# The self attention's maxima turned into rows at step 5 of 16 instead of step 9

### What is the reference?

```python
scores = jnp.einsum('bhqd,bhkd->bhqk', q, k) * scale
causal = jnp.triu(jnp.ones((S, S), bool), k=1)
scores = jnp.where(causal, -jnp.inf, scores)
attn = jax.nn.softmax(scores, axis=-1)
out = jnp.einsum('bhqk,bhkd->bhqd', attn, v)
```

### What was edited?

`TAIL` becomes 15 for the self attention also. `step_of[k]` goes from k - 11 to k - 15 and `EARLY` from 11 to 15. Piece 15 of the next unit and the split then stand at step 0, pieces 0 to 2 of the unit after next at steps 1 to 3, the turn at step 4 (the fifth), and pieces 3 to 14 at steps 4 to 15. ScalarE's `copy_max` goes from step 8 to step 4 and `send_max` from step 9 to step 5. The loads' places and the buffers stay. The cross attention is the same as before.

```diff
     NP = len(pieces)
     SLOTS = NP + 1
-    TAIL = 11 if causal else 15
+    TAIL = 15
     KT = 3 if causal else 6
     step_of = [STEPS - TAIL + (k - NP) * STEPS / NP for k in range(NP)]
     EARLY = sum(s < 0 for s in step_of)
```

### What did one profiled run look like?

How to read it: one execution, slowest core, us unless ns; L and a number is a source line. 1 busy time by engine, 2 the same in 40 slices (tenths; PEclk the granted TensorE clock), 3 DMA queues, 4 the chain that set the end, 5 groups by cost and what they waited for, 6 DMA issues and landing times. The chain is left out here.

```text
span 3083.4 us, 58524 instructions
## 1 busy us (share of the span) xinstructions
PE 2679.9 (87%) x14782; PEld 1368.5 (44%) x14783; DVE 1808.3 (59%) x3880; ACT 1441.9 (47%) x2927; POOL 589.0 (19%) x815
## 2 busy tenths in 40 slices
PE   7995999999999999999958968888634499999996
PEld 4663233333333333333315534444333467777775
DVE  4664988888878787878816645666423522222221
ACT  2332377777767676767742325665511022222221
POOL 2445000000000000000004441111022433333332
PEclk9998799999999999999979988999866699999998
DMA  6776654545554545454114656777444311121123
GB/s 205 224 224 159 69 61 62 61 62 61 62 62 61 62 62 62 61 62 61 19 55 160 202 125 124 132 133 138 95 153 150 98 31 32 31 33 31 31 33 73
DMA packets 496392, 279.26 MB, mean 91 GB/s; under 512 B 308992, under 2 KB 462480, under 8 KB 495984
## 3 DMA queue, kind: packets, MB, share of 16 engines
q1 hardware_dynamic: 465664, 235.90, 39.9%
q0 software_dynamic: 16192, 30.16, 5.1%
q10 hardware_dynamic: 14320, 10.63, 1.1%
HBM read 176.41 MB, written 103.57 MB: 91 GB/s over the span
## 5 line engine op out<-in xcount | busy, mean ns | idle before, releaser
L718 DVE TENSOR_REDUCE att_cross_neg_max<-att_cross_ps_s 128x1 f32<-128x401 f32 x2048 | 1031.0, 568 | 220.8 <-PE att_cross_ps_s L637 218.5
L793 ACT ACTIVATE att_cross_probs<-att_cross_ps_st 128x512 f32<-128x512 f32 (+1 forms) x1664 | 882.7, 601 | 340.4 <-PE att_cross_ps_st L656 322.5
L637 PE MATMUL att_cross_ps_s<-att_cross_k_pack,att_cross_q_pack 96*128 96x401 bf16 x2048 | 665.6, 348 | 30.0 <-DMA att_cross_q_pack<-q_parts 29.6
L656 PE MATMUL att_cross_ps_st<-att_cross_q_pack,att_cross_k_pack 99*128 99x512 bf16 (+1 forms) x1664 | 641.4, 389 | 34.9 <-issue 28.6
L671 PE MATMUL att_cross_ps_o<-att_cross_probs,att_cross_v_tiles 128*32 128x512 f32 (+1 forms) x3328 | 450.0, 613 | 0.1
L637 PEld LDWEIGHTS att_cross_ps_s<-att_cross_k_pack,att_cross_q_pack 96*128 96x128 bf16 x2048 | 203.1, 99 | 401.1 <-DVE att_cross_neg_max L718 238.1
L718 DVE TENSOR_REDUCE att_self_neg_max<-att_self_ps_s 128x1 f32<-128x128 f32 (+3 forms) x512 | 225.2, 486 | 159.9 <-PE att_self_ps_s L640 156.0
L656 PEld LDWEIGHTS att_cross_ps_st<-att_cross_q_pack,att_cross_k_pack 99*128 99x128 bf16 (+1 forms) x1664 | 165.4, 100 | 338.6 <-ACT att_cross_probs L793 192.8
L793 ACT ACTIVATE att_self_probs<-att_self_ps_st 128x256 f32<-128x256 f32 (+3 forms) x512 | 206.9, 440 | 146.7 <-PE att_self_ps_st L659 137.0
L1790 DVE COPY moe_hiddenT<-moe_ps_h 128x256 f32<-128x256 f32 x142 | 60.3, 424 | 297.0 <-PE moe_ps_h L1693 297.0
L764 POOL CAST att_cross_neg_max_parts<-att_cross_neg_max_merged 128x16 bf16<-128x16 f32 x32 | 6.3, 196 | 1188.9 <-DVE att_cross_neg_max_merged L711 1188.9
(11 more groups left out here) (221 smaller groups left out, 3049.6 us busy)
## 6 DMA issues: line engine op xcount, KB each, us to landing
att_cross_k_pack<-k_parts SPq DMA_DIRECT2D x192, 200.1 KB, 6.8
k_parts<-in_part SPq DMA_DIRECT2D x72, 256.0 KB, 3.1
in_rows<-in_ctx_dram SPq DMA_DIRECT2D x24, 512.0 KB, 4.3
v_rows<-in_v_biased SPq DMA_DIRECT2D x24, 512.0 KB, 2.9
att_cross_q_pack<-q_parts SPq DMA_DIRECT2D x192, 64.0 KB, 7.7
att_cross_v_tiles<-v_rows SPq DMA_DIRECT2D x128, 96.0 KB
att_self_k_pack<-k_parts SPq DMA_DIRECT2D x192, 64.0 KB, 3.6
att_self_q_pack<-q_parts SPq DMA_DIRECT2D x192, 64.0 KB, 3.6
```

Of the source, the lines that this page charges most:

```text
L637: mm = nc.tensor.matmul(ps_s[bank][:, 0:w], qp[v.buf][0:SROWS, j, q * P:(q + 1) * P], kp[v.buf][0:SROWS, j, s:s + w], start=True, stop=not ...
L656: mm = nc.tensor.matmul(ps_st[bank_of_step[s]][0:rows, q0:SEQ], kp[u.buf][0:MROWS, j, t * P:t * P + rows], qp[u.buf][0:MROWS, j, q0:SEQ], ...
L718: nc.vector.tensor_reduce(nmax[v.odd][:, j * QT + q, i:i + 1], ps_s[bank][:, 0:w], AX.X, ALU.max, negate=True).then_inc(s_read, 1)
L793: nc.scalar.activation(pr[0:rows, (u.odd * STEPS + s) % RING, q0:SEQ], ps_st[bank_of_step[s]][0:rows, q0:SEQ], ACT.Exp).then_inc(exp_done, 1)
```

### What were the times without the change?

| | before |
|---|---|
| median of 3 runs | 3095.22 us (3091.45 to 3095.96) |
| profiled execution | 3085.21 us, span 3083.4 us |
| PE, DVE, ACT busy, of the span | 87%, 59%, 47% |
| turns of the self attention (L646), first and last start | 1845.9 and 2205.7 us |
| busy in 1960 to 2040 us: PE, DVE, ACT | 68.91, 48.84, 47.79 us of 80 |
| granted clock in 1960 to 2040 us | 0.98 |

### Did it help?

Change in run time: +1.4%.

| | before | after |
|---|---|---|
| median | 3095.59 us (3091.45 to 3096.05, 4 runs) | 3137.36 us (3132.18 to 3141.97, 4 runs) |
| span of the profiled execution | 3083.4 us | 3140.1 us |
| scores of the self attention (L656), first to last start | 1851.8 to 2216.7 us, 364.9 us | 1857.2 to 2271.7 us, 414.5 us |
| mean granted clock, whole span | 0.928 | 0.919 |

After over before is 1.0137, with a 95% interval of 1.0119 to 1.0156: 42 us slower. In the two profiles the self attention alone is 49.6 us longer.

A forecast was written before the change was run, and what follows sets the result against it. No engine is full in the self attention; waits set its length. To about 3095 us before, the prediction added 61 us over 29 units and took off 4 us for the last units: 3152 us, range 3120 to 3182 us.

The forecast's parts named there:

- the wait for the rows of maxima goes: Self attention, start of a unit: rows get four more steps to land, removing TensorE's 37.1 us in 27 waits.
- a loop closes: Self attention: the piece at step 1 awaits packs loaded only after the previous unit's step 3 products; unit about 13.35 us.
- The unit becomes 13.35 us: Self attention: issuing, landing and the way from piece to products set a unit at 8.6 + 3.6 + 1.15 us, against 11.26.
- 8.6 us of issuing: Self attention, SyncE's queue: from the products' start, about 1996.66, to the last q load's issue at 2005.23.
- 3.6 us to landing: Self attention, pack loads: median time to landing, putting the packs in 12.2 us after the products.
- 1.15 us from that piece to the products: Self attention, TensorE: from the piece at step 1 to the products at step 3, 2006.77 to 2007.92.
- TensorE stalls over 3 us at step 1: Self attention, step 1: the stall for the packs is over 3 us, more than the removed wait gives back.
- The old unit is 11.26 us: Self attention: unit before, turn to turn from 2000.40 to 2011.66; about 29 of 32 units lose 2.1 us, 61 us.
- The last units, which load nothing, give back 4 us: End of the self attention: units without loads keep about 1.3 us each, 4 us together.
- 3152 us in all: Whole kernel: predicted time after the change, slower by 1.8%, range 3120 to 3182 us; chance of slower 0.90.
- The other way it could have gone, to 3058 us: Self attention: packs land before step 1, only the 37 us wait for rows goes; chance of faster 0.06.

### Why the change made the kernel slower, and where the prediction's sizes were off

The main cause is that the change makes TensorE need the k and q packs (the copies of k and q from which a unit's scores are made) of the unit after next at step 1 of a unit instead of step 5, for the first of the pieces that give its maxima. Meanwhile SyncE issues their twelve loads as late as before, behind the four V loads that wait for the products at step 3. TensorE now waits for those packs 63.8 us in 30 waits. With the twelve loads issued ahead of the V loads and nothing else altered in the changed kernel, that wait fell to 1.8 us and the time from 3137.36 to 3045.51 us. With the early pieces kept and only the turn put back to its old step the kernel took 3146.35 us: the turn's move is not what costs.

Point by point:

- *With the turn four steps earlier the wait for the rows of maxima goes.* It went: 37.1 us in 27 waits before, no longer in the list of waits after. But the earlier turn was not what it took. With the pieces early and the turn at its old step the wait was 0.4 us in 2 waits, and with the pack loads issued first in the kernel before it was 9.3 us in 20. Why the rows are in sooner in those kernels stays open. With the loads in the new order the earlier turn gained nothing (3045.51 against 3046.40 us). With the change halved (piece at step 3, turn at step 6), the kernel took 3096.51 us (ratio 0.9999 to before).
- *The first piece then waits for the packs, and a loop closes from products over V loads, pack loads and landing to that piece and the next products.* Right, and seen in the trace after: TensorE waits for the packs in 30 units, and SyncE waits for the products at the head of the V loads, 120.3 us against 66.3 us before.
- *The unit becomes 13.35 us, from 8.6 us of issuing, 3.6 us to landing and 1.15 us from that piece to the products.* The mean unit is 13.28 us, but that the sum fits so closely is luck: two of its terms were mis-sized in opposite directions. Over 28 units the time from the last pack load to the piece was 2.97 us, not 3.6; the median landing had fallen from 3.6 to 2.8 us. The way from the piece to the products was 1.76 us on average, not 1.15, as the clock fell in it: in one unit TensorE stalled from 2000.90 to 2003.00 us, and from 2003.60 to 2007.00 us the granted clock was 0.51. The 8.6 us measured 8.60 us. It too was got in a way that need not have worked: the start of the products was worked back by a unit of 11.26 us, while the trace of before has them at 1997.08 us (shown below these points). That gives 8.15 us to the last load at 2005.23 us in that unit; only the mean over the stage is 8.58 us.
- *TensorE stalls over 3 us at step 1.* Too long: 63.8 us in 30 waits are 2.1 us each. The unit is about as long as forecast, but TensorE's matmuls fill 11.13 us of it instead of 10.07 us, at the lower clock, so less is left to waiting.
- *The old unit is 11.26 us, so each of 29 units loses 2.1 us, 61 us in all.* This term was mis-sized: 11.26 us was read off one unit. The mean over 200 us of the same trace is 11.59 us, and the turn's first and last start, 1845.9 and 2205.7 us, give 11.61 us over 31 units. The loss per unit is 13.28 - 11.59 = 1.69 us, and 29 x 1.69 = 49 us, as the two profiles have it (49.6 us).
- *The last units, which load nothing, give back 4 us.* Hardly: only the last distance between two units' starts is shorter after the change, 8.50 against 8.97 us.
- *3152 us in all.* The forecast was 15 us too high. Half of that lies in the two terms just named (57 us forecast for the stage, 49.6 us measured); the other half lies between the stage in the two profiles and the 42 us of the medians.
- *The other way it could have gone, to 3058 us: the packs are in before step 1 because their loads start earlier.* Not so with the loads where they were. With the loads moved, this case is real and goes further, to 3045.51 us. The forecast counted only the wait for the rows. With the loads moved in the kernel before, the same 200 us show more: units of 9.88 us at a granted clock of 1.00, against 11.59 us at 0.97.

The products in the trace of before:

```profile
1997.08 0.43 PE L671 MATMUL att_self_ps_o<-att_self_probs,att_self_v_tiles 128*32 128x128 f32 x8
```

TensorE's waits for the packs and the rows rose by only 63.8 - 37.1 - 4.5 = 22 us. Most of the rest of the growth shows as busy time, 10.07 to 11.13 us a unit, since the same matmuls last longer at the lower clock. Part of that lies off the loop: from the products to the last pack load it was 8.58 us before and 8.60 us after, so slower matmuls there only shorten the next stall. The part between the piece and the products lies on it. It took 1.16 us in the six units after the change in which the matmuls of that stretch ran at full clock, and about 2.0 us in the sixteen from 2041 us on, in which they ran slow. From piece to piece the six lasted 12.26 to 12.71 us, 12.47 us on average, which is 0.9 us more than the 11.59 us of before; the mean unit of 13.28 us is another 0.8 us longer. So, as an estimate, about half of the loss of 1.69 us a unit would be there at full clock, and the other half is what the stalls cost by slowing TensorE behind them. No run held the clock fixed to test this.

This is how the loads came to be late: a wait written for one group of loads holds every load issued behind it. The Trainium skill, "DMA: Bandwidth & Descriptors", section "Anatomy of one DMA — SWDGE (gpsimd) path", says that DMA engines do not wait on semaphores and that any such wait happens on the issuing sequencer before dispatch. The trace agrees: the products start at 2004.61 us, the V loads at 2005.54 us and the first pack load only at 2007.78 us, though that load's own condition, the last scores of the unit before, was met by about 1999.90 us.

### What carries over to other kernels?

Before moving work to an earlier step, list everything that this work reads, and ask of each when it can be there. A change that removes a wait for one input (here 37.1 us) can ask for another input four steps sooner (here 63.8 us of waiting). In an issuing engine's program, put the loads that are needed first and whose buffers are free first ahead of loads whose condition comes later; here that alone was worth about 50 us (ratio 0.9839), more than the wait that the change was aimed at. And take a unit's length as a mean over many units (count its instructions in a long stretch), not from one of them.

### What did the runs show of the hardware?

The clock fell behind the longer stalls, and so some of the waiting became busy time. The rows of one stall in the kernel before, and of the time behind the stall after the change (columns: stretch, length, busy us of PE, PEld, DVE, ACT and POOL, granted clock, DMA share, GB/s; the DMA share of so short a stretch is not used here):

```profile
2004.70:2005.90 1.20, 0.06 (x4) 0.00 (x0) 0.21 (x1) 0.00 (x0) 0.00 (x0) 1.00 1.12 149
2005.90:2007.90 2.00, 1.97 (x16) 1.17 (x16) 1.21 (x3) 1.41 (x3) 0.00 (x0) 1.00 1.12 164
```

```profile
2007.00:2010.00 3.00, 3.00 (x30) 1.59 (x29) 1.85 (x5) 2.01 (x6) 0.00 (x0) 0.99 0.59 93
```

In these units the stall of 1.2 us before left the granted clock at 1.00 for the 2 us behind it. The stall of 2.1 us after the change was followed by 0.51 from 2003.60 to 2007.00 us, and over the whole stage the turn's matmul (L646) had a median of 314 ns instead of 217 ns. Over 200 us the granted clock was 0.97 before, 0.89 after, and 1.00 with the loads reordered in the kernel before. The Trainium skill, "TensorE: Matmul & The Clock Gate", section "What's actually happening", describes the throttled state as the default, which activity releases. The trace agrees, in that the clock was back at 0.99 from 2007 to 2010 us, when TensorE had been busy without a break since 2003.00 us.

The landing of a load was not the same in every kernel: the same 64 KB loads took a median of 3.6 us before and 2.8 us after, with the DMA engines' share at 0.74 and 0.50 of 200 us. But with the loads reordered in the changed kernel it was 2.9 us at a share of 0.77, so the share alone does not set it; what does was not tried.
